# Grouping the weight loads of a fused attention and FFN block: 144 transfers become 30, in a new order

**Trace summary.** The page is one execution under the profiler, slowest core; times in us unless marked ns, Lnnn a source line. Parts: engine busy times, 40 slices in busy tenths (PEclk is TensorE's granted clock), DMA queues, the critical chain, the costliest instruction groups (busy, mean ns, idle before and its releaser), DMA issues.

```text
span 2505.7 us, 44829 instructions; the slowest of 8 cores (2478.8 to 2505.7 us)
## 1 busy us (share of the span) xinstructions
PE 2171.1 (87%) x16400; PEld 1189.6 (47%) x16400; DVE 944.2 (38%) x2115; ACT 812.3 (32%) x1988; POOL 488.4 (19%) x660
## 2 busy tenths in 40 slices
PE   2999899899589995999939899998994999959999
PEld 2555555555234442444425555555551444424444
DVE  1555545555223231232215555545542222212222
ACT  1544544544212120222224544545541222101221
POOL 1433423323400002000003323324324000020000
PEclk9787787787689997999967787787785999979999
DMA  9000000000540008100180000000006200090001
GB/s 161 10 18 19 10 18 19 10 18 2 86 66 1 1 1 130 47 34 34 38 164 18 10 18 18 10 18 10 18 2 105 47 1 1 1 150 35 26 34 43
DMA packets 30452, 91.08 MB, mean 36 GB/s; under 512 B 3488, under 2 KB 3616, under 8 KB 30240
## 3 DMA queue, kind: packets, MB, share of 16 engines
q0 software_dynamic: 20736, 54.54, 13.6%
q1 hardware_dynamic: 9504, 33.69, 3.9%
HBM read 125.96 MB, written 16.78 MB: 57 GB/s over the span
## 4 chain that ended last, share of the span: by engine, by line
PE 82%; DMA 10%; issue 2%; ACT 2%; DVE 2%; POOL 1%; ACTq 0%; another core or an unknown queue 0%; DVEq 0%; POOLq 0%
PE P L476 13%; PE P L516 13%; PE P L469 13%; PE P L394 9%; PE P L285 7%; PE P L439 6%; PE P L240 6%; PE P L249 5%; DMA wu_sb<-wu 5%; PE P L419 4%; PE P L310 4%; DMA wq_sb<-wq 4%; DMA wd_sb<-wd 2%; DVE negmax L258 2%; PE P L501 2%
## 5 line engine op out<-in xcount | busy, mean ns | idle before, releaser
L469 PE MATMUL P<-wg_sb,xnfm 128*128 128x512 bf16 x1536 | 594.3, 387 | 93.6 <-DMA wg_sb<-wg 93.6
L476 PE MATMUL P<-wu_sb,xnfm 128*128 128x512 bf16 x1536 | 594.2, 387 | 37.6 <-DMA wu_sb<-wu 37.6
L277 POOL TENSOR_TENSOR mprobs<-eprobs,recip 128x384 bf16<-128x384 bf16 x512 | 412.0, 826 | 872.8 <-DVE recip L270 678.5
L487 DVE TENSOR_SCALAR usb<-P 128x512 bf16<-128x512 f32 x192 | 132.8, 692 | 816.6 <-PE P L501 651.1
L483 ACT ACTIVATE gsb<-P 128x512 bf16<-128x512 f32 x192 | 114.6, 597 | 889.3 <-PE P L469 889.2
L264 ACT ACTIVATE eprobs<-P,negmax 128x384 bf16<-128x384 f32 x512 | 292.5, 576 | 241.6 <-DVE negmax L258 233.1
L516 PE MATMUL P<-wd_sb,hfm 128*128 128x512 bf16 x1536 | 362.8, 379 | 2.0 <-DMA wd_sb<-wd 2.0
L469 PEld LDWEIGHTS P<-wg_sb,xnfm 128*128 128x128 bf16 x1536 | 151.5, 99 | 286.6 <-issue 112.1
L394 PE MATMUL P<-xnfm,wq_sb 128*128 128x128 bf16 x4096 | 239.8, 222 | 42.3 <-DMA wq_sb<-wq 41.1
L258 DVE TENSOR_REDUCE negmax<-P 128x1 f32<-128x384 f32 x512 | 260.3, 550 | 23.7 <-PE P L249 23.7
L476 PEld LDWEIGHTS P<-wu_sb,xnfm 128*128 128x128 bf16 x1536 | 152.1, 99 | 229.8 <-issue 55.3
(11 more groups left out here) (47 smaller groups left out, 1540.6 us busy)
## 6 DMA issues: line engine op xcount, KB each, us to landing
xbuf<-x SPq DMA_DIRECT2D x32, 512.0 KB, 3.8
y<-yout SPq DMA_DIRECT2D x32, 512.0 KB, 2.6
wq_sb<-wq POOLq DMA_DIRECT2D x16, 768.0 KB, 29.0
wg_sb<-wg POOLq DMA_DIRECT2D x32, 384.0 KB, 20.9
wu_sb<-wu POOLq DMA_DIRECT2D x32, 384.0 KB, 23.5
wd_sb<-wd POOLq DMA_DIRECT2D x48, 256.0 KB, 41.7
wo_sb<-wo POOLq DMA_DIRECT2D x16, 256.0 KB, 48.8
mk_sb<-masks SPq DMA_DIRECT2D x1, 96.0 KB, 3.3
```

The costliest lines, as they stand in the source:

```text
L277: add("g", (lambda pj, ea, rb: lambda e: e.tensor_tensor(out=mprobs[:, pj, :], in0=ea, in1=rb, op=ALU.mult))(pj, ea, rb), reads=(f"ep{pj}" ...
L469: add("t", (lambda d, nb, ti, gb: lambda e: e.matmul(P[gb][:, :], xnfm[:, d, ti * 128:(ti + 1) * 128], wg_sb[:, d, nb * 512:(nb + 1) * 512 ...
L476: add("t", (lambda d, nb, ti, ub: lambda e: e.matmul(P[ub][:, :], xnfm[:, d, ti * 128:(ti + 1) * 128], wu_sb[:, d, nb * 512:(nb + 1) * 512 ...
```

**Starting point.**

| What | Value |
|---|---|
| Time, two runs | 2505.62 and 2642.44 us, median 2574.03 us |
| The profiled execution's own time | 2507.31 us |
| Its span, slowest core (all cores 2478.8 to 2505.7 us) | 2505.7 us |
| PE busy | 2171.1 us (87%) |
| DVE, ACT, POOL busy | 944.2, 812.3, 488.4 us |
| Chain that ended last | PE 82%, DMA 10%, issue 2%, ACT 2%, DVE 2%, POOL 1% |
| PE idle before gate matmuls (line 469), for `wg_sb` loads | 93.6 us |
| PE idle before up matmuls (line 476), for `wu_sb` loads | 37.6 us |
| PE idle before Q/K matmuls (line 394), for `wq_sb` loads | 41.1 us |
| PE idle before down matmuls (line 516), for `wd_sb` loads | 2.0 us |
| GpSimd's DMA queue | 20,736 packets, 54.54 MB |

**Task.**

```python
x = L0_attn_x
xn = _layernorm(x, axis=-1)
x = x + attn(xn, w_qkv, w_out) + ffn(xn, w_gate, w_up, w_down)
# attn: qkv = xn @ w_qkv; per head softmax over a causal window of 256 keys;
#       out @ w_out
# ffn:  h = silu(xn @ wg.T) * (xn @ wu.T); h @ wd.T, with w = int32 * (1/127)
```

**Modification.** Each group of transfers (one per chunk of 128 rows) becomes one transfer whose source is viewed as partition, chunk, column. Gate and up weights have two groups of four chunks in place of four groups of two, and the order in the queue changes: before, gate and up chunks alternated through all eight chunks and the down weights came last; after, one loop issues gate chunks 0 to 3, up 0 to 3, down 0 to 5, gate 4 to 7, up 4 to 7, down 6 to 11. The attention weights keep their order and groups, with one transfer per group.

```diff
     def load_attn_weights():
         for grp in range(2):
-            keys = []
-            for d in range(4 * grp, 4 * grp + 4):
-                ks = _wkeys(W_QKV_OFF + d * 6144, 6144)
-                keys += ks
-                add("g", (lambda d: lambda e: e.dma_start(
-                    out=wq_sb[:, d, :], in_=wq_d[d * 128:(d + 1) * 128, :]))(d),
-                    writes=ks, dma=f"dwa{grp}")
+            keys = _wkeys(W_QKV_OFF + 4 * grp * 6144, 4 * 6144)
+            add("g", (lambda grp: lambda e: e.dma_start(
+                out=wq_sb[:, 4 * grp:4 * grp + 4, :],
+                in_=wq_d[4 * grp * 128:(4 * grp + 4) * 128, :].rearrange(
+                    "(d p) n -> p d n", p=128)))(grp),
+                writes=keys, dma=f"dwa{grp}")
             sc.fence_writes(f"dwa{grp}", keys)
...
     def load_ffn_weights(hh):
-        for grp in range(4):
-            kg, ku = [], []
-            for d in range(2 * grp, 2 * grp + 2):
...
+        for grp in range(2):
+            kg = _wkeys(W_G_OFF + 4 * grp * 3072, 4 * 3072)
+            add("g", (lambda grp: lambda e: e.dma_start(
+                out=wg_sb[:, 4 * grp:4 * grp + 4, :],
+                in_=wg_d[4 * grp * 128:(4 * grp + 4) * 128,
+                         hh * 1536:(hh + 1) * 1536].rearrange(
+                    "(d p) n -> p d n", p=128)))(grp),
+                writes=kg, dma=f"dwg{grp}")
             sc.fence_writes(f"dwg{grp}", kg)
+            ku = _wkeys(W_U_OFF + 4 * grp * 3072, 4 * 3072)
+            add("g", (lambda grp: lambda e: e.dma_start(
+                out=wu_sb[:, 4 * grp:4 * grp + 4, :],
...
+                writes=ku, dma=f"dwu{grp}")
             sc.fence_writes(f"dwu{grp}", ku)
-        for grp in range(2):
-            kd = []
-            for c in range(6 * grp, 6 * grp + 6):
...
+            kd = _wkeys(W_D_OFF + 6 * grp * 2048, 6 * 2048)
+            add("g", (lambda grp: lambda e: e.dma_start(
+                out=wd_sb[:, 6 * grp:6 * grp + 6, :],
+                in_=wd_d[hh * 1536 + 6 * grp * 128:
+                         hh * 1536 + (6 * grp + 6) * 128, :].rearrange(
+                    "(c p) n -> p c n", p=128)))(grp),
+                writes=kd, dma=f"dwd{grp}")
             sc.fence_writes(f"dwd{grp}", kd)
```

More of the change, by code:

```diff
@@ L171, in load_attn_weights @@
         for grp in range(2):
-            keys = []
-            for d in range(4 * grp, 4 * grp + 4):
-                ks = _wkeys(W_QKV_OFF + d * 6144, 6144)
-                keys += ks
-                add("g", (lambda d: lambda e: e.dma_start(
-                    out=wq_sb[:, d, :], in_=wq_d[d * 128:(d + 1) * 128, :]))(d),
-                    writes=ks, dma=f"dwa{grp}")
-            sc.fence_writes(f"dwa{grp}", keys)
[L180 to L186, removed]
+            keys = _wkeys(W_QKV_OFF + 4 * grp * 6144, 4 * 6144)
@@ new lines, in load_attn_weights @@
+            add("g", (lambda grp: lambda e: e.dma_start(
[3 more added lines that the diff above has]
+                writes=keys, dma=f"dwa{grp}")
+            sc.fence_writes(f"dwa{grp}", keys)
+        keys = _wkeys(W_OUT_OFF, 8 * 2048)
+        add("g", lambda e: e.dma_start(
+            out=wo_sb[:], in_=wo_d.rearrange("(d p) n -> p d n", p=128)),
+            writes=keys, dma="dwo")
@@ L187, in load_attn_weights @@
         sc.fence_writes("dwo", keys)
     def load_ffn_weights(hh):
-        for grp in range(4):
-            kg, ku = [], []
-            for d in range(2 * grp, 2 * grp + 2):
[L193 to L206, removed]
-            sc.fence_writes(f"dwg{grp}", kg)
-            sc.fence_writes(f"dwu{grp}", ku)
@@ L209, in load_ffn_weights @@
-        for grp in range(2):
-            kd = []
-            for c in range(6 * grp, 6 * grp + 6):
[L212 to L218, removed]
+        for grp in range(2):
[6 more added lines that the diff above has]
+                writes=kg, dma=f"dwg{grp}")
+            sc.fence_writes(f"dwg{grp}", kg)
+            ku = _wkeys(W_U_OFF + 4 * grp * 3072, 4 * 3072)
+            add("g", (lambda grp: lambda e: e.dma_start(
+                out=wu_sb[:, 4 * grp:4 * grp + 4, :],
+                in_=wu_d[4 * grp * 128:(4 * grp + 4) * 128,
+                         hh * 1536:(hh + 1) * 1536].rearrange(
+                    "(d p) n -> p d n", p=128)))(grp),
+                writes=ku, dma=f"dwu{grp}")
+            sc.fence_writes(f"dwu{grp}", ku)
+            kd = _wkeys(W_D_OFF + 6 * grp * 2048, 6 * 2048)
[5 more added lines that the diff above has]
+                writes=kd, dma=f"dwd{grp}")
```

**After the run.** The kernel now needs 1.2% more time.

The changed kernel is slower by 1.15%: the ratio to the kernel before is 1.0115, with a 95% interval of 1.0093 to 1.0137. The compared executions took 2533.5 to 2535.4 us after and 2503.4 to 2508.2 us before, a difference of about 29 us.

A forecast was written before the change was run, and what follows sets the result against it. DMA engines were taken to set the pace at the six weight loads. About 10 us in each of four FFN stages, 40 us, plus 2.6 and 2.6, about 45 us on 2505.6 us, gave 2551 us, range 2518 to 2582 us.

The forecast's parts named there:

- The main cause: In each FFN stage, half the down weights stands ahead of the second gate and up groups: 9.0 us later.
- Fewer transfers: At the six weight loads, fewer transfers move the same bytes, so no faster load was expected.
- The strongest way to a faster kernel: At six weight loads, a cost per transfer: 30 instead of 144 save about 9 us each, 54 us, time about 2497 us.
- a term of nothing: At the gate and up loads, nothing was charged for landing changes other than the down weights ahead.
- the four more matmuls behind the last up group: In each FFN stage, seven matmuls are left instead of three, four more at 0.43 us: 1.7 us.
- the later starts: Whole groups wait for later readers: 2.6 us at the second half's attention load, half that at each of two FFN loads.
- The wait for down weights: In each FFN stage, TensorE's 0.75 us wait for the down weights goes away.

**Why the prediction was right in direction and too large in size.**

**The main cause, as forecast: half of the down weights stands ahead of the second half of the gate and up weights.** The first step of an FFN stage needs all gate and up chunks, the DMA engines are full (share 1.05 while TensorE waits for the second gate group), and the 1.6 MB in front of them are paid in full. With the changed kernel's down loads put back behind all gate and up loads, and nothing else undone, it took 2501.5 us in place of about 2534 us (ratio to the kernel before 0.998 in place of 1.0115). With both down groups ahead it took 2566.7 us (1.0244). TensorE's wait for the second gate group in the first FFN stage was 5.33, 15.11 and 23.98 us with none, one and two of them ahead. The prediction charged 9.0 us per stage for the order, from the 18.1 us in which the kernel before received all down weights. The measure of it is the landing, the time from the end of the stage before to the last up group: 43.73 us in the changed kernel and 35.16 us with the down loads put back, so 8.6 us (mean of four stages and 8 cores). That term was right.

**Fewer transfers gain little here, also as forecast.** The strongest way to a faster kernel was a cost per transfer, a fifth of each load, that 30 transfers in place of 144 would save (time 2497 us). It did not happen. With the sequence gate, up, gate, up, down in fours, the kernel took a ratio of 0.9974 with single chunks and 0.998 with merged ones; with the order of before, merging in pairs gave 1.0023. Merging did shorten a load in fours, from its first issue to the last up group, from 41.9 to 40.8 us, which is 3% and not a fifth; loads between two FFN stages start 1.3 us later for it, because a whole group waits for its last reader. The engines were full already: while a weight load of the kernel before runs, the DMA share is 1.01 at 160 GB/s. The Trainium skill, "DMA: Bandwidth & Descriptors", section "Bandwidth", has the rule to batch transfers to at least 1 MiB for 75% of peak; in these runs, where many transfers stand in the queue behind each other, going from 384 KB to 1536 KB gained those 3% of a load and nothing measurable in the kernel's time, so here the measurement decides. The Trainium skill, "HBM Reference", section "Specifications (TRN2)", gives about 358 GB/s to each core when both cores of a pair stream; the 160 GB/s are bf16 as landed, from f32 or int32 of twice the size (125.96 MB are read from HBM in all: twice the queue's 54.5 MB, and 16.8 MB of `x`), so about 320 GB/s are read by this estimate, which is near it. The trace does not show it as a limit: in one stretch of 2.9 us behind the last up group the changed kernel landed 215 GB/s, about 430 GB/s read. What sets the rate of these loads is not shown.

**The steps that failed: three terms of the sum, 45 us forecast against 29 us.** First, the prediction took the landing of the gate and up weights for unchanged but for the down weights in between, a term of nothing. But the change also sends them in fours (four gate, four up) where they alternated chunk by chunk, and that alone ends a load earlier: with single chunks in fours and the down weights last, the last up group landed 35.6 us after the stage before, against 36.9 us, and the kernel took 0.26% less. With merged transfers the gain is 1.7 us per stage, 6.8 us in all (147.45 against 140.65 us), and this already includes the later start of two of the loads. Second, the four more matmuls behind the last up group were priced at 1.7 us, at half clock. They cost 0.7 us: from the last up group to the first transpose of the hidden tile it took 7.0 us after and 6.3 us before (mean of four stages and 8 cores). The stretch at half clock behind the last up group, granted 0.50, did not get longer by them: 4.4 us before and 4.1 us after in the same mean, so the four cost about four full-speed starts of 0.22 us in place of four of 0.43 us. Third, the later starts were charged with 5.2 us in all, 2.6 us for the attention load of the second half and 1.3 us for each of two FFN loads, and about 1 us was paid.

**The small terms.** The starts themselves came later as forecast: the second FFN load starts 7.0 us ahead of the end of the stage before (958.07 to 965.09) where it was 8.3 us (949.95 to 958.27), and the second attention load 5.3 us ahead (1265.50 to 1270.80) where it was 7.9 us (1246.91 to 1254.81). But the delay was mostly not paid: the merged FFN loads with the down weights last land in the second and fourth FFN stage as single ones do (34.4 and 33.0 us against 34.3 and 32.7 us), and TensorE's wait in the second attention stage grew by about 1 us (12.4 to 13.6 us, mean of 8 cores). The wait for down weights, a sum of 2.7 us over the four stages in the mean of the cores, went as forecast (3.0 us). The account in measured terms is 34.3 us for the order (four times 8.57), -6.8 for the sequence in fours, 2.8 for the matmuls, -2.7 for the down wait and about 1 for the attention load: about 28.6 us, where the mean span rose by 27.8 us.

**What stays open.** Why a load whose gate and up chunks go in fours ends sooner than one that alternates single chunks, and one that alternates merged pairs ends 1.0 us later, was not isolated; all three move the same bytes through the same queue. A different start is not the reason for the first: the loads of single chunks in fours start 6.3 us ahead of the stage's end in the mean, as those of the kernel before do.

**What to carry to other kernels.**

When the DMA engines are full, price a load by the bytes that stand before the last one that the first consumer needs: here 1.6 MB in front of it cost 8.6 us, while merging the transfers moved a load by 3% at most. When small loads are folded into one loop of large ones, check that the loop still ends with what is needed last: here one loop header, added, was worth 1.35%. And when the matmuls behind a wait are priced, look at which of them the trace runs at full clock.

**What the runs showed that I had not expected.**

- The sequence of the loads within the same bytes matters by itself: gate and up in fours took 0.26% off (ratio 0.9974, 0.9961 to 0.9986), and merged pairs added 0.23% (1.0023, 1.0009 to 1.0036).
- A merged transfer's record on GpSimd is 0.75 to 0.90 us long, that of a single chunk 0.53 to 0.77 us (all cores). GpSimd's busy time fell from 488.4 to 435.7 us; its share of the chain that ended last was 1% before and 0% after, and no run here tried what that is worth.
- Neighbouring cores end apart, in the kernel after 2511.0 and 2531.9, 2529.0 and 2511.0, 2517.6 and 2531.2, 2531.0 and 2515.1 us, 13.6 to 20.9 us in each of these pairs; which one is first changes from run to run. In the kernel after, 10.3 to 12.1 us of it arise at the four FFN loads: in every stage the core of a pair that reached the load first also had the shorter landing (cores 0 and 1 in the first stage, 45.0 and 47.2 us). No run here tried why.
